# Routed feed-forward experts: earlier index and low parts of w1, range of the scores by one matmul, last expert in halves

**Profile.** How to read it: one execution, slowest core, us unless ns; L and a number is a source line. 1 busy time by engine, 2 the same in 40 slices (tenths; PEclk the granted TensorE clock), 3 DMA queues, 4 the chain that set the end, 5 groups by cost and what they waited for, 6 DMA issues and landing times.

```text
span 404.8 us, 7092 instructions
## 1 busy us (share of the span) xinstructions
PE 307.6 (76%) x2506; PEld 237.1 (59%) x2506; DVE 228.5 (56%) x827; ACT 157.8 (39%) x332; POOL 174.6 (43%) x273
## 2 busy tenths in 40 slices
PE   2887078578798879899994423499978979699992
PEld 2452055334565557677673312389876859599991
DVE  4482069223994465667679477657686776721100
ACT  2245003424445454456662200355342515254430
POOL 7255002002244574546756103443829173686511
PEclk9999575859999989969998555599999999979997
DMA  7929935962584056901012681014452736352000
GB/s 235 216 79 243 244 110 130 220 225 75 158 172 98 28 182 173 196 29 54 30 55 78 257 314 39 15 52 153 137 207 79 232 98 219 130 180 68 14 26 26
DMA packets 41378, 53.39 MB, mean 132 GB/s; under 512 B 3504, under 2 KB 35584, under 8 KB 41216
## 3 DMA queue, kind: packets, MB, share of 16 engines
q1 hardware_dynamic: 39184, 46.60, 40.9%
q0 software_dynamic: 2048, 6.29, 5.0%
q10 hardware_dynamic: 112, 0.05, 0.0%
HBM read 40.15 MB, written 12.58 MB: 130 GB/s over the span
## 4 chain that ended last, share of the span: by engine, by line
PE 28%; issue 13%; POOL 10%; DVE 9%; DMA 4%; ACT 2%; SPq 1%; DVEq 0%; POOLq 0%; ACTq 0%
PE bank L1169 7%; PE bank L1180 5%; POOL w_lo L554 5%; PE bank L1060 2%; POOL out_dram L534 2%; PE bank L1006 2%; PE bank L1105 2%; DMA q_st<-parts_d 2%; PE bank L1045 2%; POOL probs L546 1%; DVE cmp L890 1%; PE bank L1030 1%; PE bank L1130 1%; PE bank L1111 1%; PE bank L1117 1%
## 5 line engine op out<-in xcount | busy, mean ns | idle before, releaser
L770 DVE TENSOR_REDUCE mx<-bank 128x4 f32<-128x512 f32 x64 | 43.6, 685 | 38.7 <-PE bank L1030 38.5
L623 ACT ACTIVATE probs<-bank 128x512 f32<-128x512 f32 x64 | 38.3, 598 | 49.4 <-PE bank L1045 48.7
L1169 PE MATMUL bank<-hT_hl,w_hi 128*128 128x256 f32 x256 | 53.3, 307 | 2.8 <-DVE hT_hl L961 2.8
L1030 PE MATMUL bank<-k_st,q_st 96*128 96x128 bf16 x256 | 27.8, 239 | 24.1 <-DMA q_st<-parts_d 21.4
L674 ACT ACTIVATE rem<-bank,vec_cols 128x256 f32<-128x256 f32 x64 | 30.4, 475 | 39.7 <-PE bank L1169 39.7
L1169 PEld LDWEIGHTS bank<-hT_hl,w_hi 128*128 128x128 f32 x256 | 42.4, 204 | 3.8 <-DVE hT_hl L961 3.2
L1030 PEld LDWEIGHTS bank<-k_st,q_st 96*128 96x128 bf16 x256 | 20.4, 108 | 35.6 <-DMA q_st<-parts_d 22.6
L501 POOL TENSOR_TENSOR hml<-rem,hml 128x512 bf16<-128x512 f32 x16 | 18.4, 1155 | 53.0 <-ACT hml L576 53.0
L1180 PE MATMUL bank<-w_late,rem 128*128 128x256 f32 x160 | 37.8, 385 | 0.0
L1169 PE MATMUL bank<-hT_hl,w_lo 128*128 128x256 f32 x128 | 37.6, 294 | 0.0
L546 POOL DMA_INDIRECT probs<-rows_d,idx x12 | 12.3, 1029 | 54.5 <-ACT idx L659 52.5
(11 more groups left out here) (152 smaller groups left out, 676.4 us busy)
## 6 DMA issues: line engine op xcount, KB each, us to landing
w_late<-in_L_ffn_w_dram SPq DMA_DIRECT2D x10, 1024.0 KB, 7.6
parts_d<-hml SPq DMA_DIRECT2D x8, 768.0 KB, 3.7
k_st<-parts_d SPq DMA_DIRECT2D x24, 256.0 KB, 4.5
q_st<-parts_d SPq DMA_DIRECT2D x24, 256.0 KB, 6.9
w_own<-in_L_ffn_w_dram SPq DMA_DIRECT2D x6, 1024.0 KB, 7.9
rows_d<-rows SPq DMA_DIRECT2D x16, 256.0 KB, 2.2
x_sb<-in_x_dram SPq DMA_DIRECT2D x4, 512.0 KB, 8.7
c_sb<-in_ctx_dram SPq DMA_DIRECT2D x4, 512.0 KB, 9.0
```

The costliest lines, as they stand in the source:

```text
L623: act.activation(probs[:, n % 4, :], t_bank[n % 2][:, :], ACT.Exp, scale=SCALE).then_inc(exp_done, 1)
L770: dve.tensor_reduce(mx[:, i % 2, sub * HQ:(sub + 1) * HQ], s_bank[n % 2][:, :].rearrange("p (h k) -> p h k", h=HQ), AX.X, ALU.max).then_in ...
L1030: ins = pe.matmul(s_bank[n % 2][:, k * P:(k + 1) * P], q_st[0:STACK, g % 2, h, tok:tok + P], k_st[0:STACK, g % 2, h, tok:tok + P], start=T ...
L1169: ins = pe.matmul(bank[4 + n % 2][:, 0:CAP], w1_hl[a][:, c, f * P:(f + 1) * P], hT_hl[:, b, c, :], start=(c == 0 and k == 0), stop=(c == K ...
```

**Starting point.**

| | kernel before |
|---|---|
| median of 3 runs | 406.73 us |
| profiled execution, own time | 406.52 us |
| span of the profile, mean granted TensorE clock | 404.8 us, 0.876 of 2.4 GHz |
| last scores copied; first COUNT compare | 227.02 us; 230.44 us |
| first list of tokens; second gather DMA issued; first rows transposed; first UP | 247.97; 250.55; 256.50; 260.23 us |
| end of the last DOWN; last scatter issued; end | 396.96; 399.20; 404.8 us |
| TensorE busy in 260 to 280, 280 to 300, 300 to 320, 320 to 340 us | 19.68, 17.53, 17.71, 17.71 us |
| TensorE busy in 340 to 352, 352 to 366, 366 to 380, 380 to 397 us | 9.41, 13.42, 14.00, 16.93 us |
| granted clock in the first four; in the last four of these stretches | 0.91, 1.00, 1.00, 1.00; 1.00, 0.76, 1.00, 1.00 |

**Reference program.**

```python
x = x + xattn(layernorm(x), ctx)                     # 16 sequences of 128 tokens, 16 heads
feat = layernorm(x).reshape(2048, 256)
scores = layer_norm(feat, g, b) @ centroids.T        # 2048 x 8
for e in range(8):                                   # balanced_assignment
    s = where(taken, -inf, scores[:, e])
    idx[e] = top_k(s, 256); taken[idx[e]] = True
for e in range(8):
    h = layer_norm(feat[idx[e]], g, b)               # 256 x 256
    h = gelu(h @ w1[e] + b1[e])                      # 256 x 1024
    out[idx[e]] = feat[idx[e]] + h @ w2[e] + b2[e]
x = x + out
```

**Patch.**

- INDEX of an expert comes right behind its RANK in the order, where before it came behind two or three COUNT passes of the next expert. The routing leads by 13 steps where it was 17.
- GpSimd makes the low parts of w1 of an expert ahead of that expert's gather, where before they came behind the gather and the scatter.
- The range of the scores is found by one matmul of ones with a diagonal of the maxima, where before a transpose, a maximum and a second matmul did it; some small VectorE operations move to the attention or behind the first compare.
- The last expert's DOWN halves go to two PSUM banks, and each half is added and scattered by itself.
- A GELU activation on one column stands ahead of the experts on ScalarE.

```diff
@@ -41,10 +41,10 @@
     HOT_PIECES = 2
     SPLIT_AT = 6
     COUNT_PARTS = 4
-    INDEX_AT = 2
-    LEAD = 17
+    LEAD = 13
     PASSES = {"GATHERED": 4.0, "UP": 6.0, "DOWN": 8.0}
     OWN_AFTER = {"COUNT": 13.0, "RANK": 25.0, "INDEX": 0.0}
+    EARLY_COUNT = 9.0
     GATHER_AT = 3
     XN_PIECES = 7
     POOL_ROOTS = NB - 5
@@ -267,14 +269,8 @@
         ahead = []
         for e in range(E):
             if e < E - 1:
-                for k in range(NPASS):
-                    ahead.append(("COUNT", e, k))
-                    if e >= 1 and k == INDEX_AT:
-                        ahead.append(("INDEX", e - 1, 0))
-            else:
-                ahead.append(("INDEX", e - 1, 0))
-            ahead.append(("RANK", e, 0))
-        ahead.append(("INDEX", E - 1, 0))
+                ahead += [("COUNT", e, k) for k in range(NPASS)]
+            ahead += [("RANK", e, 0), ("INDEX", e, 0)]
         own = [("GATHERED", 0, 0)]
         for e in range(E):
             own += [("UP", e, f) for f in range(FC)]
@@ -282,12 +278,12 @@
                 own.append(("DOWN", e, n))
                 if n == GATHER_AT and e + 1 < E:
                     own.append(("GATHERED", e + 1, 0))
-        expert_order, done, due, finished = [], 0, 0.0, []
+        expert_order, done, due, finished, split = [], 0, 0.0, [], []
         for n, step in enumerate(ahead):
-            expert_order += finished + [step]
-            finished = []
+            expert_order += finished + [step] + split
+            finished, split = [], []
             if n >= LEAD:
-                due += OWN_AFTER[step[0]]
+                due += EARLY_COUNT if step[0] == "COUNT" and step[1] == 1 else OWN_AFTER[step[0]]
             while done < len(own) and PASSES[own[done][0]] / 2 <= due:
                 piece = own[done]
                 due -= PASSES[piece[0]]
@@ -295,8 +291,11 @@
                 expert_order.append(piece)
                 if piece[0] == "DOWN" and piece[2] == FC - 1:
                     finished.append(("RES", piece[1], 0))
-                if piece[0] == "GATHERED" and piece[1] == 0 or piece[0] == "DOWN" and piece[2] == SPLIT_AT and piece[1] + 1 < E:
-                    expert_order.append(("SPLIT", piece[1] + (piece[0] == "DOWN"), 0))
+                if piece[0] == "GATHERED" and piece[1] == 0:
+                    split.append(("SPLIT", 0, 0))
+                    due = min(due, 0.0)
+                if piece[0] == "DOWN" and piece[2] == SPLIT_AT and piece[1] + 1 < E:
+                    expert_order.append(("SPLIT", piece[1] + 1, 0))
         for piece in own[done:]:
             expert_order.append(piece)
             if piece[0] == "DOWN" and piece[2] == 1:
@@ -531,14 +530,27 @@
             def scatter(e):
                 pool.wait_ge(res_ready, e + 1)
                 for h in range(2):
+                    if e == E - 1 and h == 1:
+                        pool.wait_ge(res_ready, E + 1)
                     pool.indirect_dma_start(out_f, bass.IndirectOffsetOnAxis(ap=idx[:, e % IS, h:h + 1], axis=0),
                                             res[:, e % 2, h, :], None).then_inc(out_done[e % 2], 16)
 
             for s in range(2):
                 pool.wait_ge(rows_out[s], 16 * (NB // 2))
             pool.wait_ge(b2_in, 16)
+            def split_w1(e):
+                for c in range(W1_PIECES):
+                    pool.wait_ge(w1_rounded, W1_PIECES * e + c + 1)
+                    if c == 0 and e >= 2:
+                        pool.wait_ge(up_full, FC * (e - 1))
+                    pool.tensor_tensor(w1_piece(w1_lo[e % 2], c), w1_piece(w1_sb[e % NW], c),
+                                       w1_piece(w1_hi[e % 2], c).bitcast(F32), ALU.subtract).then_inc(w1_split, 1)
+
+            split_w1(0)
             for e in range(E):
                 s = e % GR
+                if e >= 1:
+                    split_w1(e)
                 pool.wait_ge(idx_ready, e + 1)
                 if e >= GR:
                     pool.wait_ge(res_ready, e - GR + 1)
@@ -547,12 +559,6 @@
                                             bass.IndirectOffsetOnAxis(ap=idx[:, e % IS, h:h + 1], axis=0)).then_inc(got_in[s], 16)
                 if e >= 2:
                     scatter(e - 2)
-                for c in range(W1_PIECES):
-                    pool.wait_ge(w1_rounded, W1_PIECES * e + c + 1)
-                    if c == 0 and e >= 2:
-                        pool.wait_ge(up_full, FC * (e - 1))
-                    pool.tensor_tensor(w1_piece(w1_lo[e % 2], c), w1_piece(w1_sb[e % NW], c),
-                                       w1_piece(w1_hi[e % 2], c).bitcast(F32), ALU.subtract).then_inc(w1_split, 1)
                 pool.wait_ge(got_in[s], 32 * (e // GR + 1))
                 pool.tensor_tensor(got[s][:, :, D:], got[s][:, :, D:], b2_bc[:, e, :].unsqueeze(1).broadcast_to([P, 2, D]),
                                    ALU.add).then_inc(base_ready, 1)
@@ -650,6 +656,7 @@
             act.wait_ge(st_full, NQ * NB)
             for c in range(W1_PIECES):
                 round_w1(0, c)
+            act.activation(warm[:, :], vec_cols[:, 0:1], ACT.Gelu_apprx_tanh)
             for what, e, f in expert_order:
                 if what == "INDEX":
 
@@ -770,6 +777,15 @@
                     dve.tensor_reduce(mx[:, i % 2, sub * HQ:(sub + 1) * HQ],
                                       s_bank[n % 2][:, :].rearrange("p (h k) -> p h k", h=HQ),
                                       AX.X, ALU.max).then_inc(max_done, 1)
+                elif what == "QUAD" and i == NB and sub == 0:
+
+                    dve.wait_ge(consts, 8)
+                    dve.wait_ge(max_done, NQ * NB)
+                    seq(dve.memset(scan[:, 0:1], FAR))
+                    seq(dve.memset(lim, 0.0))
+                    seq(dve.tensor_scalar(thr0[:, :], thr_iota[:, :], -HALF, None, ALU.add))
+                    seq(dve.tensor_scalar(thr[:, :], thr_iota[:, :], 0.5 / HALF, None, ALU.mult))
+                    seq(dve.tensor_copy(tok_f, tok_val[:, :]))
                 elif what == "MM":
                     dve.wait_ge(max_done, NQ * (i + 1))
                     seq(dve.tensor_scalar(mm[:, i % 2, 0, :], mx[:, i % 2, :], -1.0, None, ALU.mult))
@@ -837,31 +853,22 @@
 
 
             dve.wait_ge(free, frees["dve"])
-            dve.tensor_reduce(big1[:, :], sc[:, :, :].rearrange("p e b -> p (e b)"), AX.X, ALU.max,
-                              apply_absolute_value=True).then_inc(rt_dve, 1)
-            seq(dve.memset(scan[:, 0:1], FAR))
+            seq(dve.tensor_reduce(big1[:, :], sc[:, :, :].rearrange("p e b -> p (e b)"), AX.X, ALU.max,
+                                  apply_absolute_value=True))
+            seq.wait()
+            dve.tensor_scalar(big_diag, ident[:, :], big1[:, 0:1], None, ALU.mult).then_inc(rt_dve, 1)
             dve.wait_ge(rt_pe, 1)
-            seq(dve.memset(lim, 0.0))
-            seq(dve.tensor_reduce(big2[:, 0:1], count_bank[0:1, 0:P], AX.X, ALU.max))
+            seq(dve.tensor_reduce(big2[:, 0:1], count_bank[:, 0:P], AX.X, ALU.max))
             seq.wait()
             seq(dve.tensor_scalar(big2[:, 1:2].bitcast(U32), big2[:, 0:1].bitcast(U32), 0x7F800000, None, ALU.bitwise_and))
             seq.wait()
-            dve.tensor_scalar(big2[:, 0:1], big2[:, 1:2], 2.0, 2.0 ** -100, ALU.mult, ALU.max).then_inc(rt_dve, 1)
-            dve.wait_ge(rt_pe, 2)
-            seq(dve.tensor_copy(rng[:, :], count_bank[:, 0:1]))
+            seq(dve.tensor_scalar(rng[:, :], big2[:, 1:2], 2.0, 2.0 ** -100, ALU.mult, ALU.max))
             seq.wait()
 
             seq(dve.tensor_scalar(rng[:, :].bitcast(U32), rng[:, :].bitcast(U32), -1.0,
                                   float((254 + BITS - 1) << 23), ALU.mult, ALU.add))
             seq.wait()
-            seq(dve.tensor_scalar(sc[:, :, :].rearrange("p e b -> p (e b)"), sc[:, :, :].rearrange("p e b -> p (e b)"),
-                                  rng[:, 0:1], None, ALU.mult))
-            dve.wait_ge(consts, 8)
-            seq(dve.tensor_scalar(thr0[:, :], thr_iota[:, :], -HALF, None, ALU.add))
-            seq(dve.tensor_scalar(thr[:, :], thr_iota[:, :], 0.5 / HALF, None, ALU.mult))
-            seq(dve.tensor_copy(tok_f, tok_val[:, :]))
-            seq.wait()
-            seq(dve.tensor_copy(cur[:, 0, :], sc[:, 0, :]))
+            seq(dve.tensor_scalar(cur[:, 0, :], sc[:, 0, :], rng[:, 0:1], None, ALU.mult))
             seq.wait()
 
             waiting = []
@@ -886,6 +893,9 @@
                 if k == 0:
                     dve.tensor_tensor(cmp[:, :, :], cur[:, 0, :].unsqueeze(1).broadcast_to([P, NT, NB]),
                                       thr0[:, :].unsqueeze(2).broadcast_to([P, NT, NB]), ALU.is_ge).then_inc(cmp_ready, 1)
+                    if e == 0:
+                        seq(dve.tensor_scalar(sc[:, 1:, :].rearrange("p e b -> p (e b)"),
+                                              sc[:, 1:, :].rearrange("p e b -> p (e b)"), rng[:, 0:1], None, ALU.mult))
                 else:
```

(23 more changed lines are left out.)

**After the run.** The changed kernel takes 427.72 us, the median of 4 runs (422.73 to 432.22), beside 407.23 us of the kernel before on the same chip (405.1 to 409.61): slower. The ratio is 1.04, with an interval of 1.034 to 1.046; it is taken from the two lower runs of the changed kernel (422.73 and 424.97, 423.85 in the mean), since the two upper ones (430.47 and 432.22) were disturbed. The loss is thus 16.6 us by the two lower runs and 20.5 us by the medians. The profiled execution took 422.73 us, its span is 421.0 us.

A forecast was written before the change was run, and what follows sets the result against it. TensorE was taken to bound the kernel from 260 to 397 us. The sum 406.7 - 5 - 1.6 - 10.6 - 2.2 + 27 + 3 = 417, with one clock loss of 2.2 us, gave 419 us, range 405 to 433.

The forecast's parts named there:

- The earlier first UP, 5 us: Before the expert phase: early index, shorter range step and shorter lead bring the first UP from 260.23 to about 255.2 us.
- The halves of the last expert, 1.6 us: At the kernel's end: the two DOWN halves hide one scatter and part of an add, saving 1.6 us.
- The 10.6 us of idle time before: TensorE from 260 to 397 us: its idle time of about 10.6 us was taken out of the sum as mostly removed.
- 3 us left of waits for VectorE: Expert phase: 3 us added to the sum for what remains of TensorE's waits for VectorE.
- the more even order: Order of steps in the expert phase: should remove most of TensorE's 10.6 us of idle time.
- The stall of 3.9 us at seven experts, 27 us: TensorE ahead of each of seven experts: gathered rows land 8.1 us behind the last UP, filling work covers about 4.2.
- the term of the clock: After the stalls: a lower granted clock costs 2.2 us each time, up to 15 us for seven; one loss was taken.
- the 2.2 us of the kernel before: Slow clock that followed the longest stall in the kernel before: expected to go, 2.2 us taken out.
- The two terms: Expert phase: the stalls at seven experts, 27 us, and one loss of 2.2 us to a lower clock, added together.

**Why the prediction was right in its direction and mechanism, and too low.**

The forecast was 419 us, range 405 to 433, slower with 0.73; the kernel took 427.72 us beside 407.23, or 423.85 in the mean of its two lower runs, from which the ratio of 1.040 is taken.

The main cause of the loss is that GpSimd, which works in order, makes the last low part of w1 ahead of the gather. That part waits for a rounding behind the expert's last UP (the pieces of the first product). So the gather begins 2.7 us after the last UP instead of 1.1 us before it, and TensorE stands in seven waits, 19.4 us in all instead of 0.7. With only that one piece put behind the gather the kernel took 407.48 us (ratio 1.004 instead of 1.040). With only the order on GpSimd changed in the kernel before, it took 432.15 us beside 406.31 of the kernel before in the same call, 25.8 more.

- The earlier first UP, 5 us: right, 5.55 us in the profiles (33.21 to 27.66 us from the last scores). Of this 0.55 is the shorter range step, whose first compare comes 2.87 us behind the last scores instead of 3.42. The first list of tokens comes 3.0 us earlier (17.9 instead of 20.95 us behind the last scores), the other 2.5 us are gained between the list and the UP. What the GELU on one column does is in no run by itself.
- The halves of the last expert, 1.6 us: right, 1.57 us from the last add to the end.
- The 10.6 us of idle time before would mostly go, with 3 us left of waits for VectorE: the waits of 6.3 us for compares went, and not by the more even order that the forecast gave as the reason. In the kernel before they stood behind a VectorE subtraction on the gathered rows (SPLIT) that took 2.95 to 3.53 us beside GpSimd's low parts, and 0.69 in the changed kernel. With GpSimd's order put back they were 13.7 us. But 5.4 us of waits for one-hot rows at INDEX came up, 0.9 at each of six experts, where 2.8 stood before, because low parts now run on GpSimd while VectorE makes these rows (1.23 us a half in that phase, 0.69 alone). What remains was 2.4 us more than said.
- The stall of 3.9 us at seven experts, 27 us: the mechanism was right, the size too large. At the third expert the gathered rows were there 7.6 us after the last UP where 8.1 was forecast, since the landing took 3.6 us from the start of the second DMA and not the 4.46 that was taken from the one gather on the chain before. The waits were 1.8 to 3.9 us, 19.4 in all, also because DOWN pieces at a low clock filled more of them.
- The step that failed is the term of the clock: one loss of 2.2 us was put in and the 2.2 us of the kernel before taken out, so TensorE's busy time was to stay as it was, with up to 15 us told as possible. TensorE's busy time in the phase rose by 12.1 us. With low parts of 4 columns instead of 512 and the gather ahead of the last of them, the matmuls being the same and the clock 0.98, that busy time was 127.5 us, so about 11 of the 12.1 are the clock. For the phase from the first UP to the last add the forecast was 19.4 us more, all of it idle time; measured were 27.1, with 15.0 of idle time and 12.1 of busy time. That the total came as near as it did is in part luck: the idle time was put 4.4 us too high, the busy time 12.1 us too low.
- The two terms were added as if they were apart, and they aren't. With 26 unused matmuls in each wait the clock was 0.97 instead of 0.92 and the phase only 3.3 us shorter, and the time did not move beyond its interval. From one transposing of gathered rows to the next it took 21.1 us in the changed kernel where the clock stayed at 1.00, and 22.8 where it was 0.85; in the kernel before it was 18.3 to 19.1 for three experts in the middle. In the slower stretch TensorE was busy 3.1 us longer, and 1.3 us of it only shortened the next wait. So the 11 us of clock are not 11 us of the kernel's time.
- What the prediction did not see is why the low parts were moved: with them put back behind the gather, and all else changed, the kernel still took 416.4 us. VectorE's SPLIT subtraction then takes up to 4.2 us instead of 0.69, and TensorE waits 13.7 us for compares.

So the change as a whole lost 16 to 20 us, and its parts don't add: GpSimd's order alone costs 25.8, the rest alone 10.1. That the rest can gain is shown by the run with the gather before the last piece and 4-column low parts, 395.13 us beside 409.86 of the kernel before; that one leaves out most of the low parts of six experts, so it says where time lies, not that it can be had.

**What to carry to other kernels.**

Before a piece of work is put ahead of a transfer in an in-order queue, look for the latest event that its last part waits for; when that comes later than what the transfer itself needs, split the piece and leave the last part behind the transfer. One piece of four decided 16 to 20 us here. When a wait and the low clock behind it recur in a loop, compare the period of the loop, not the sum of both. Before elementwise work on GpSimd is moved, look at which VectorE operations it stood beside and which it will stand beside.

**What the runs showed of the hardware.**

A VectorE subtraction with both inputs in SBUF did not share with GpSimd's elementwise work, and did not get in between two of its instructions either. With the low parts put back behind the gather, GpSimd had four low parts and one addition back to back; a subtraction that began during the third of them took 3.89 us instead of 0.69, and ended 0.55 us after the last. In the kernel before the same is seen at four experts. One at 348.26 us is 3.06 us long and ended at 351.32, GpSimd's row of five at 350.77; the others take 3.53, 2.95 and 3.21 us and also end 0.55 to 0.56 us after the row. In the changed kernel GpSimd waits for a rounding between its pieces, and one-hot rows that VectorE makes beside them lost only 0.5 us a half on average.

The Trainium skill, "SBUF — State Buffer", section "SBUF: two separate sides", says that a VectorE instruction with two SBUF inputs and a GpSimd instruction that reads SBUF take a shared pair of ports exclusively, whichever starts first, for the whole instruction. By that the traces agree that one blocks the other and neither is merely slowed; but the 3.89 us span more than the one GpSimd instruction that was running, 1.25 us, so here the measurement goes further.

In the changed kernel the granted clock went to 0.50, the lower of its two levels (1.2 of 2.4 GHz), behind a wait of 3.58 us of TensorE (from about 292 to 294 us), and again from 305.5 to 308.5 us behind 0.91 us of waiting and 1.15 us of matmuls of 2 columns. Behind the wait of 2.34 us before 269.36 it was 1.00 up to the next wait for gathered rows. The length of the wait alone does not decide it: with the low parts at 4 columns the clock was 0.50 right behind waits of 2.32 and 2.87 us. With 26 unused matmuls ahead of each wait for gathered rows it was 0.97 from the first UP to the last add, although the 0.91 us waits at INDEX were still there.
